# Graph network on one core: node tiles paired in the sorted order, and a quarter of the weighting in the one-hot

### Which function is being tuned?

```python
def _L1_gnn_ref(x, edge_index, W_w, W_b, a_w, a_b):      # x: 6250 x 128
    h = x @ W_w + W_b
    row, col = (edge_index[0], edge_index[1])            # 100,000 edges, sorted by col
    e = h[row] @ a_src + h[col] @ a_dst + a_b
    e = jax.nn.leaky_relu(e, negative_slope=0.01)
    attention = jax.nn.softmax(e, axis=0)
    msg = attention * h[col]
    out = jax.ops.segment_sum(msg, row, num_segments=N_NODES)
    return out
```

### What was edited?

Each node tile now begins at a multiple of 256 rows, so two steps that follow each other belong to the same node tile. TensorE accumulates both into one PSUM result and VectorE adds one result per two steps. The sorted rows grow from 832 steps to 880, and so does the filling (220 transfers instead of 208). The ring has ten groups instead of eight, and the results rotate through five PSUM banks instead of eight. ScalarE scales three of the four steps of a group; for the fourth VectorE makes its one-hot with the weight as its value instead of 1, so that the row itself stays unscaled.

```diff
+PAIR = 2
+SLOTS = 10
+SORTED = PAIR * ((EP + RT * (PAIR * P - 1)) // (PAIR * P))
+SORTED = SLOTS * G * -(-SORTED // (SLOTS * G))
...
-                staggered(a, PER, (act, 0, TILE_GROUPS), (fill, 0, STEP_GROUPS))
-                a.wait_ge(fill_done, 16 * STEP_GROUPS)
+                staggered(a, PER, (act, 0, TILE_GROUPS), (fill, 0, SORTED // G))
+                a.wait_ge(fill_done, 16 * (SORTED // G))
...
-                link(v.tensor_scalar(total, k.psum[:, 0, SB * NT:(SB + 1) * NT], float(P - 1), None, ALU.add))
+                link(v.tensor_scalar(total, k.psum[:, 0, SB * NT:(SB + 1) * NT], float(PAIR * P - 1), None, ALU.add))
                 link(v.tensor_copy(tiles_i, total))
-                link(v.tensor_scalar(tiles_i, tiles_i, 7, None, ALU.arith_shift_right))
+                link(v.tensor_scalar(tiles_i, tiles_i, 8, None, ALU.arith_shift_right))
...
-    SLOTS = 8
-    TURNS = STEPS // (SLOTS * G)
+    TURNS = SORTED // (SLOTS * G)
+    PAIRS = G // PAIR
+    ON_SCALAR = G - 1
+    BANKS = SLOTS // 2
...
+        sums = lambda g, h: k.psum[:, g % BANKS:g % BANKS + 1, h * D:(h + 1) * D]
...
-                    for q in range(G):
+                    for q in range(ON_SCALAR):
                         ins = nc.scalar.activation(ring[:, g * G + q, 0:D], ring[:, g * G + q, 0:D], ACT.Copy,
                                                    scale=weight[:, g, q:q + 1])
...
-                        pe.wait_ge(added, G * n + G)
+                        pe.wait_ge(added, PAIRS * n + PAIRS)
                         for q in range(G):
-                            mm = pe.matmul(k.psum[:, g, q * D:(q + 1) * D], oh[:, g, q, :], ring[:, g * G + q, 0:D],
-                                           start=True, stop=True)
+                            mm = pe.matmul(sums(g, q // PAIR)[:, 0, :], oh[:, g, q, :], ring[:, g * G + q, 0:D],
+                                           start=(q % PAIR == 0), stop=(q % PAIR == PAIR - 1))
...
-                    v.tensor_tensor(oh[:, g], k.lane[:].unsqueeze(1).to_broadcast([P, G, P]),
-                                    ring[:, g * G:(g + 1) * G, D + 1:D + 2].to_broadcast([P, G, P]),
-                                    ALU.is_equal).then_inc(oh_ready, 1)
+                    v.tensor_tensor(oh[:, g, 0:ON_SCALAR], k.lane[:].unsqueeze(1).to_broadcast([P, ON_SCALAR, P]),
+                                    ring[:, g * G:g * G + ON_SCALAR, D + 1:D + 2].to_broadcast([P, ON_SCALAR, P]),
+                                    ALU.is_equal)
+                    v.wait_ge(weighed, SLOTS * i + g + 1)
+                    for q in range(ON_SCALAR, G):
+                        ins = v.tensor_scalar(oh[:, g, q, :], k.lane[:], ring[:, g * G + q, D + 1:D + 2], weight[:, g, q:q + 1],
+                                              ALU.is_equal, ALU.mult)
+                    ins.then_inc(oh_ready, 1)
...
-                    if g * G % U == 0:
-                        regs["node"] = load_steps(nc, v, k.order, n * G, NT - 1)
+                    if g == 0:
+                        regs["node"] = load_steps(nc, v, k.order, n * PAIRS, NT - 1, SLOTS * PAIRS)
                     v.wait_ge(product, n + 1 + SLOTS)
-                    for q in range(G):
-                        t = bass.ds(regs["node"][g * G % U + q], 1)
-                        v.wait_ge(added, G * n + q + SLOTS * G)
-                        v.tensor_tensor(agg[:, t, :], agg[:, t, :], k.psum[:, g:g + 1, q * D:(q + 1) * D],
-                                        ALU.add).then_inc(added, 1)
+                    for h in range(PAIRS):
+                        t = bass.ds(regs["node"][g * PAIRS + h], 1)
+                        v.wait_ge(added, PAIRS * (n + BANKS) + h)
+                        v.tensor_tensor(agg[:, t, :], agg[:, t, :], sums(g, h), ALU.add).then_inc(added, 1)
```

### Where does the old version spend its time?

One profiled execution on the slowest core, in us unless ns is written; L12 is line 12 of the kernel. 1 busy time (PEld: TensorE's weight loads), 2 busy tenths in 40 slices (PEclk: granted clock), 3 DMA queues, 4 the chain that ended last, 5 costly groups with the idle time before them and its releaser, 6 DMA issues. The chain is left out here.

```text
span 5461.6 us, 98938 instructions
## 1 busy us (share of the span) xinstructions
PE 3942.8 (72%) x21586; PEld 3392.6 (62%) x21587; DVE 3383.7 (62%) x8848; ACT 1286.2 (24%) x2426; POOL 3245.9 (59%) x3303
## 2 busy tenths in 40 slices
PE   4655665535999999957775666666654999999987
PEld 3555555524888888846664555555543777777765
DVE  6555555575433433347777677777777677777666
ACT  1111111112333333346663111111104222222211
POOL 4777777713777777730000777777760777777760
PEclk7777677655666656567777566666667999999998
DMA  5666666612333333334441444444432666666651
GB/s 140 154 156 155 156 157 156 145 19 61 102 106 102 102 104 104 102 92 112 112 111 54 130 128 129 128 128 129 127 102 79 188 180 178 180 179 178 179 166 40
DMA packets 640707, 689.16 MB, mean 126 GB/s; under 512 B 96871, under 2 KB 506427, under 8 KB 640478
## 3 DMA queue, kind: packets, MB, share of 16 engines
q0 software_dynamic: 132032, 325.99, 22.0%
q1 hardware_dynamic: 398750, 306.82, 20.8%
q10 hardware_dynamic: 109824, 55.39, 3.6%
HBM read 553.47 MB, written 134.38 MB: 126 GB/s over the span
## 5 line engine op out<-in xcount | busy, mean ns | idle before, releaser
L1326 POOL DMA_INDIRECT R<-table_kv,h_idx x832 | 812.3, 976 | 878.4 <-DVE h_idx L1379 625.6
L1515 POOL DMA_INDIRECT X<-table_ps,r_idx x832 | 814.1, 978 | 413.0 <-issue 228.0
L1140 POOL DMA_INDIRECT by_src<-R,p_idx x832 | 814.5, 979 | 317.1 <-issue 223.5
L625 POOL DMA_INDIRECT R<-table,c_idx x784 | 761.1, 971 | 268.2 <-issue 227.7
L1353 PE MATMUL psum<-R,h_oh 128*128 128x137 f32 x1664 | 374.2, 390 | 398.8 <-DVE R L1433 395.2
L656 PE MATMUL psum<-R,c_oh 128*128 x1664 | 345.9, 373 | 420.2 <-ACT R L666 252.2
L1353 PEld LDWEIGHTS psum<-R,h_oh 128*128 128x128 f32 x1664 | 315.4, 272 | 442.1 <-DVE R L1433 433.3
L656 PEld LDWEIGHTS psum<-R,c_oh 128*128 128x128 f32 x1664 | 294.2, 266 | 469.6 <-issue 469.6
L1532 PE MATMUL psum<-w_L_gnn_re_w,r_ea 128*128 128x256 f32 x1664 | 506.2, 386 | 81.0 <-DVE early_cols L1576 79.6
L996 PE MATMUL psum<-src_score,R 128*128 128x50 f32 x1664 | 439.3, 356 | 31.5 <-issue 22.7
L1234 PE MATMUL psum<-R 128*128 128x128 f32 x1664 | 351.0, 377 | 147.1 <-DVE R L1248 144.8
(11 more groups left out here) (316 smaller groups left out, 7494.7 us busy)
## 6 DMA issues: line engine op xcount, KB each, us to landing
by_src<-fill ACTq DMA_DIRECT2D x208, 260.0 KB
R<-by_src SPq DMA_DIRECT2D x208, 260.0 KB
r_ea<-in_ea_t SPq DMA_DIRECT2D x832, 64.0 KB
R<-in_ea_t SPq DMA_DIRECT2D x196, 256.0 KB
R<-rel_rows SPq DMA_DIRECT2D x104, 256.0 KB
R<-lo_rows SPq DMA_DIRECT2D x104, 256.0 KB
h_rel<-rel_rows SPq DMA_DIRECT2D x208, 128.0 KB
r_rel<-rel_rows SPq DMA_DIRECT2D x208, 128.0 KB, 3.3
```

Of the source, the lines that this page charges most:

```text
L625: g.indirect_dma_start(out=rows[:, u, :], out_offset=None, in_=table, in_offset=bass.IndirectOffsetOnAxis(ap=idx[:, j // GROUPS % 2, u:u + ...
L1140: g.indirect_dma_start(out=by_src, out_offset=bass.IndirectOffsetOnAxis(ap=idx[:, u:u + 1], axis=0), in_=rows[:, u, :], in_offset=None).th ...
L1326: g.indirect_dma_start(out=rows[:, u, :], out_offset=None, in_=table, in_offset=bass.IndirectOffsetOnAxis(ap=idx[:, u:u + 1], axis=0)).the ...
L1515: g.indirect_dma_start(out=rows[:, u, :], out_offset=None, in_=table, in_offset=bass.IndirectOffsetOnAxis(ap=idx[:, u:u + 1], axis=0)).the ...
```

### What were the times without the change?

| what | value |
|---|---|
| median of three runs | 5465.58 us |
| the profiled execution, time / span | 5463.36 / 5461.6 us |
| TensorE busy in the span | 3942.8 us (72%) |
| VectorE busy | 3383.7 us (62%) |
| GpSimd busy | 3245.9 us (59%) |
| ScalarE busy | 1286.2 us (24%) |
| attend stage, 2399.2 to 2894.4 us: TensorE / VectorE / ScalarE busy | 350.95 / 353.39 / 301.00 us |
| the same stretch: granted TensorE clock, share of the DMA engines | 0.71, 0.45 |
| mean granted clock of the execution | 0.739 |

### What happened to the run time?

Run time went down by 2.9%.

The changed kernel takes 5309.3 us (median of four runs, 5298.61 to 5314.82) where the kernel before took 5470.7 us beside it: a ratio of 0.9705, 95% interval 0.9688 to 0.9722, 161 us less.

The account below looks back on a forecast made before the run. It took VectorE (1.65 us a group) and TensorE (1.64 to 1.75) as equal bounds of the attend stage, hence 1.8 us; 220 groups make 396 us, 99 less, and fills cost about 4 us: 5372 us, range 5335 to 5430.

Parts of the forecast that it names:

- the direction: Whole kernel: faster at 0.95, within 0.3% at 0.03, slower at 0.02; 5372 us predicted.
- VectorE's one-hot and adds pace the stage: Attend stage before the change: VectorE sets the pace, one-hot 0.61 us between starts, four adds 1.58 us, loads about 0.19 us.
- 220 groups instead of 208 are a small loss: Attend stage: 880 rows instead of 832 make 220 groups, 396 us in all, 99 us less than before.
- the transfers of rows run ahead: Attend stage: transfers land about 3 us after issue, yet ScalarE's last group begins 13 us before VectorE's, so loads run ahead.
- the twelve added fills at 4 us: End of the convolution: 12 more fills take some 16 us, finish about 12 us before VectorE, so cost about 4 us.
- TensorE as an equal bound: Attend stage: TensorE's unchanged matmuls become a bound equal to VectorE, 1.64 to 1.75 us a group at mixed clock 0.71.
- 0.15 us for two bounds that do not overlap: Attend stage: two equal bounds seldom overlap fully, so 1.8 us a group was taken, against 1.65 us for VectorE.
- VectorE's group was sized too large: Attend stage: VectorE at 1.65 us a group: one-hot 0.48, weighted tile 0.27, two adds 0.72, gap 0.1, loads 0.1 us.
- the stage of 396 us that was forecast: Attend stage: 220 groups at 1.8 us each give 396 us, 99 us less than the 495 us before.

### Why the forecast had the direction and missed the size

**The cause of the gain.** VectorE sets the pace of the attend stage before and after, and pairing the steps halves its adds into the node sums. With four adds a group put back, and all else of the change kept, the stage takes 475.4 us instead of 331.6: the halved adds are 144 us of the 164 us that the stage lost. With one of the two remaining adds left out as well, in one run, it lost another 97 us, so VectorE is still the limit after the change.

**The other 20 us.** The kernel with four adds back is 20 us shorter in this stage than the kernel before. By distances between starts this is made of three terms: twelve more groups at 2.0 us (+24 us); 22 pauses of about 1.56 us instead of 52 of 1.16 us, for register loads and turns of the loop (-26 us); and a steady group of 2.005 us instead of 2.09 (208 x 0.085 = -18 us), where a shorter one-hot and two fewer register operations outweigh the weighted tile. The sum of -20 us agrees, but the three were not tried one by one.

**Where the forecast was right.** It said that VectorE's one-hot and adds pace the stage, which the runs above show, and so the direction was not luck. It said that 220 groups instead of 208 are a small loss: at 1.36 us a group twelve more are 16 us, which is worked out and not tried. It said that the transfers of rows run ahead; ScalarE, which uses them first, still began its last group 9 us before VectorE did. And it put the twelve added fills at 4 us: the stage began between 0 and 5.6 us later than before in the five kernels that have them. (Before, the fills finished about 19 us ahead of VectorE's last add of that stage, near 1107 and 1126 us, and not 12.)

**The first step that failed: TensorE as an equal bound.** The forecast took 1.64 to 1.75 us a group for TensorE from the mixed clock of 0.71 before, and added 0.15 us for two bounds that do not overlap. But that clock belonged to the old pace. Before, TensorE often idled 0.9 to 1.9 us between groups of eight matmuls, and its granted clock changed between its two levels, 1.2 and 2.4 GHz, as in these lines of its timeline before (start us, us, what ran [idle before <-releaser]):

```profile
2525.61 1.15 PE L1234 MATMUL psum<-R 128*128 128x128 f32 x8 [0.94 <-DVE R L1248]
2528.71 1.15 PE L1234 MATMUL psum<-R 128*128 128x128 f32 x8 [1.94 <-DVE R L1248]
2530.80 4.16 PE L1234 MATMUL psum<-R 128*128 128x128 f32 x16 [0.94 <-DVE R L1248]
```

The first two groups took 1.15 us each at a granted clock of 1.00, the next two 2.08 us each at 0.50. The 3.27 us for two groups that the forecast halved to 1.64 us mix the two levels: the clock was 0.50 in their first 1.15 us and 0.76 in the rest. In the changed kernel TensorE idles 0.2 us in most groups, the clock of the stage is 0.97, and most groups take 1.15 us. With one more operation on VectorE, which brought the group to 1.69 us, the stage took 371.9 us at a clock of 0.94, and VectorE waited for no product. The 0.15 us did not exist, and 220 x 0.15 = 33 us of the miss is this term.

The Trainium skill, "TensorE: Matmul & The Clock Gate", section "HAM oscillation — how this bites in real kernels", tells of a kernel whose TensorE waits for a transfer after each burst of matmuls, falls back to its half clock and begins the next burst slow. The traces agree for the stage as a whole: the granted clock was 0.71 with a group of 2.38 us, 0.81 with 2.16 us, 0.94 with 1.69 us and 0.97 with 1.51 us. They do not show it burst by burst: in the lines above the group that began after 1.94 us of waiting ran at full clock, and the one that began after 0.94 us next to it at half.

**The second step: VectorE's group was sized too large.** The forecast was 1.65 us with the loads (its terms add up to 1.67); the measured mean is 331.6 / 220 = 1.51 us. The adds are the error: it took 0.72 us for the two and a gap of 0.1, where they cost 0.63 us from their start to the next one-hot, as the next instruction begins before the last add has ended. The one-hot (0.48 forecast, 0.47 measured) and the weighted tile (0.27 and 0.26) were right; the pauses were 0.15 us a group instead of 0.1, of which the loads are 0.11 and the turn of the loop, which the forecast left out, 0.04. The difference of 0.14 us in 220 groups is 31 us. Both steps together are the 64 us between the stage of 396 us that was forecast and the 331.6 us measured. (From 5465.58 us, 99 us less and 4 us more are 5370.6 us, where the forecast has 5372.) The same reading had seemed to fit the kernel before: 0.61 us for the one-hot, 1.58 for four adds and 0.19 for the loads add up to the measured 2.38 us a group. That was luck, since from start to start the group is 2.09 us, and the pauses are 0.29.

The Trainium skill, "VectorE: DVE Perf Modes", section "The TRN2 errata", gives (N + 151) / 0.96 ns for an fp32 add of two tensors with N elements in a partition, measured there at 512 and 2048. An estimate from it is 557 ns for 384 and 291 ns for 128; the trace has 553 for the one-hot and 284 to 286 for the adds. They agree within 3%, but these are durations, and the pace came from distances between starts.

**What the change costs within itself.** Moving every fourth tile's weight to VectorE loads the engine that is the limit. With all four steps of a group scaled by ScalarE again, the stage is 307 us against 332 and the kernel took 5285.03 us, 0.9668 of the kernel before (0.9643 to 0.9693). ScalarE then runs at 1.36 us a group, with 7.0 us of waiting in all where it had 74.6, and becomes the limit.

**What stays open.** No run forced TensorE to its lower clock at VectorE's new pace. At 2.1 us a group it would have held the stage, so the higher clock was needed for the gain; this is worked out from groups at the low clock, not tried. Why the clock rises with the pace was not tested either; the runs show only that it does.

### What carries over to other kernels?

When one engine paces a pipeline, read its cost as the distance from start to start over one full round, pauses included, and do not add whole durations or gaps a second time. Do not take a second engine's time at a mixed clock as its bound: here TensorE kept waiting for VectorE, and its clock rose from 0.71 to 0.97 when VectorE got faster. When work is moved between engines to balance them, ask which engine paces the stage after the change, not before it: here the halved adds were the gain, and the weight moved to VectorE gave some of it back.

### What was not expected of the hardware?

An add whose place comes from a register costs more when that place is new. Four adds with four register operations of 57 ns take 1.57 us, and four with two take 1.35 us, about 0.11 us for each one spared; inside the second kernel, too, an add begins 0.32 us after the one before it when they share a place and 0.43 us when they do not. That the register operation is the cause is argued, not tried alone. TensorE's granted clock rose with the pace of the stage: 0.81 at 2.16 us a group, 0.94 at 1.69 us. The transfers of 260 KB reached 243 GB/s, at a share of the DMA engines of 0.92, when the stage ran at 1.07 us a group.
